# Batch 0's first projections, squares, rotations and sums placed inside the entry of a decoder kernel

**Profile.** The page is one execution under the profiler, slowest core; times in us unless marked ns, Lnnn a source line. Parts: engine busy times, 40 slices in busy tenths (PEclk is TensorE's granted clock), DMA queues, the critical chain, the costliest instruction groups (busy, mean ns, idle before and its releaser), DMA issues.

```text
span 933.2 us, 36495 instructions
## 1 busy us (share of the span) xinstructions
PE 888.9 (95%) x15804; PEld 613.4 (66%) x15804; DVE 748.1 (80%) x1558; ACT 564.4 (60%) x1033; POOL 468.7 (50%) x440
## 2 busy tenths in 40 slices
PE   8776899999999999999999999999999999999985
PEld 5632467677677677667667667767767667767764
DVE  4466888888888898898898888888888888888542
ACT  3323557667666656666666765765765766766652
POOL 0147546537536636636735735744744754654400
PEclk9789999999999999999999999999999999999997
DMA  5101102201202201202210211210211210210100
GB/s 166 52 0 42 42 2 79 79 3 43 80 11 82 77 4 41 81 26 67 77 32 24 73 47 54 66 42 25 67 54 36 66 42 25 67 43 2 48 9 11
DMA packets 27327, 44.07 MB, mean 47 GB/s; under 512 B 4480, under 2 KB 15936, under 8 KB 27168
## 3 DMA queue, kind: packets, MB, share of 16 engines
q1 hardware_dynamic: 26480, 41.49, 15.5%
q10 hardware_dynamic: 688, 0.25, 0.1%
HBM read 18.84 MB, written 0.52 MB: 21 GB/s over the span
## 4 chain that ended last, share of the span: by engine, by line
PE 90%; DVE 3%; issue 3%; ACT 2%; POOL 2%; DMA 0%; POOLq 0%; SPq 0%; DVEq 0%
PE front L777 27%; PE front L784 10%; PE back L863 9%; PE scores L807 8%; PE weighed L839 8%; PE back L891 6%; PE front L820 5%; PE back L850 4%; PE back L943 3%; PE scores L796 2%; PE back L870 2%; PE back L884 1%; PE back L876 1%; DVE rope_b L1163 1%; DVE rope L1159 1%
## 5 line engine op out<-in xcount | busy, mean ns | idle before, releaser
L1343 POOL TENSOR_TENSOR rope<-rope,rope_b 128x512 f32<-128x512 f32 x192 | 242.0, 1278 | 126.2 <-DVE rope_b L1163 126.1
L777 PE MATMUL front<-wqkv,xk 128*128 128x512 f32 x576 | 296.6, 611 | 9.2 <-DVE rope_b L1163 6.6
L1351 POOL TENSOR_TENSOR rope<-rope,rnorm 128x512 f32<-128x512 f32 x192 | 195.6, 1047 | 65.5 <-DVE rnorm L1186 65.5
L1010 ACT ACTIVATE sq<-front 128x512 f32<-128x512 f32 x192 | 114.4, 596 | 121.7 <-PE front L777 119.3
L1159 DVE TENSOR_TENSOR rope<-front,rot 128x512 f32<-128x512 f32 x192 | 132.4, 690 | 65.0 <-ACT sq L1010 63.7
L1027 ACT COPY qk_t<-front 128x512 f32<-128x512 f32 x192 | 108.1, 589 | 78.2 <-PE front L784 78.2
L1163 DVE TENSOR_TENSOR rope_b<-front,rot 128x512 f32<-128x512 f32 x192 | 130.5, 680 | 0.0
L777 PEld LDWEIGHTS front<-wqkv,xk 128*128 128x128 f32 x576 | 96.4, 191 | 51.0 <-issue 30.1
L1140 DVE TENSOR_REDUCE ssq<-sq 128x8 f32<-128x512 f32 x192 | 127.8, 676 | 0.7
L1364 POOL TENSOR_TENSOR rstd<-var,minus_half 128x2 f32<-128x2 f32 x24 | 17.0, 708 | 207.1 <-DVE var L1225 207.1
L784 PE MATMUL front<-ident,rope 128*128 128x128 f32 x768 | 111.9, 278 | 7.6 <-DVE rope_b L1163 3.2
(11 more groups left out here) (213 smaller groups left out, 1288.9 us busy)
## 6 DMA issues: line engine op xcount, KB each, us to landing
v_late<-v SPq DMA_DIRECT2D x48, 390.0 KB, 3.7
wqkv<-in_wqkv SPq DMA_DIRECT2D x36, 256.0 KB, 2.8
v_late<-v SPq DMA_DIRECT2D x24, 130.0 KB, 3.6
wo<-in_wo SPq DMA_DIRECT2D x6, 512.0 KB, 3.9
w<-in_w SPq DMA_DIRECT2D x6, 341.0 KB, 3.9
w<-in_w SPq DMA_DIRECT2D x6, 192.0 KB, 2.5
qk_scale<-in_qk_scale SPq DMA_DIRECT2D x6, 128.0 KB, 3.8
o_t<-in_x_nb SPq DMA_DIRECT2D x2, 256.0 KB, 3.9
```

What stands on the lines that cost most here:

```text
L777: mm(bank[:, :], xk[:, b, t * P:(t + 1) * P], wqkv[:, c * CH:(c + 1) * CH], start=True, stop=True).then_inc(s_proj, 1)
L1010: fn(sq[:, n % 4, :], bank_of("project", n)[:, :], ACT.Square).then_inc(s_sq, 1)
L1343: tt(ch, ch, rope_b[:, n % 4, :], ALU.add).then_inc(s_radd, 1)
L1351: tt(ch3, ch3, rnorm[:, t, c * HC:(c + 1) * HC].unsqueeze(2).broadcast_to([P, HC, DH]), ALU.mult).then_inc(s_rope, 1)
```

**Timings so far.**

| | before |
|---|---|
| median of 3 runs | 936.9 us (935.75 to 937.07) |
| the profiled execution's own time | 934.99 us |
| span of the profiled execution | 933.2 us |
| PE, matmul busy | 888.9 us (95%) |
| DVE busy | 748.1 us (80%) |
| ACT busy | 564.4 us (60%) |
| POOL busy | 468.7 us (50%) |

**Reference program.**

```python
# entry, first half: linear attention, residual, LayerNorm
x = _layernorm(x + attn(x))
# entry, second half: cross attention to the context, residual, LayerNorm
q = einsum('bqd,dh->bqh', x, Wq) + bq; k, v = (ctx @ Wk + bk), (ctx @ Wv + bv)
x = _layernorm(x + softmax(q k^T) v)
# six layers, then x = _layernorm(x + stack(x))
for i in range(6):
    q, k, v = split(shift_tokens(x) @ Wqkv[i], 3)        # 128 -> 3 x 1024
    q, k = l2norm(q) * qs, l2norm(k) * ks                # sums of squares per head
    q = q * cos * scale + rotate_half(q) * sin * scale   # k the same with 1 / scale
    k = k * cos / scale + rotate_half(k) * sin / scale
    x = local_attention(q, k, v) @ Wo[i] + x
    x = ffn_layer(shift_tokens(x)) + x
```

**Change tried.**

`step(0)` is no longer issued behind the entry. Its projections, squares, rotations and sums are called at fixed places within the entry's code of each engine, and the run of steps begins at 1. The rotations write `rope` and `rope_b` and the squares `sq`, so the entry's temporaries that lay there and are still alive move: `keys`, `values_e` and `y` to the buffers of the final LayerNorm, `ysq` and `yc` to a new one. The entry's own instructions keep their order.

```diff
@@ -184,8 +184,8 @@
             if PASSES - B <= i - lag < PASSES:
                 stage(i - lag)
 
-        def run(step):
-            for i in range(PASSES + LAST_LAG):
+        def run(step, begin=0):
+            for i in range(begin, PASSES + LAST_LAG):
                 step(i)
 
         def window(side, u):
@@ -235,9 +235,8 @@
         qk4 = qk_t[:, :, :, :].rearrange("p a c n -> p (a c n)").rearrange("p (g n) -> p g n", n=T)
         rope4 = rope[:, :, :].rearrange("p t (g n) -> p (t g) n", n=T)
         q_e, k_e, neg_q, neg_k = (qk4[:, i, :] for i in range(4))
-        v_e, masked, att, y = (rope4[:, i, :] for i in range(4))
+        v_e, masked, att = (rope4[:, i, :] for i in range(3))
         flat = lambda ap: ap[:, :, :].rearrange("p a n -> p (a n)")
-        keys, values_e, ysq, yc = flat(sq)[:, 0:T], flat(sq)[:, T:2 * T], flat(rope_b)[:, 0:T], flat(rope_b)[:, T:2 * T]
         soft = probs[:, :, :, :].rearrange("p h x k -> p (h x k)").rearrange("p (i k) -> p i k", k=N)
         soft_t = probs_t[:, :, :].rearrange("p h q -> p (h q)").rearrange("p (b n) -> p b n", n=2 * N)
         w_e = [o[:, 0, i * P:(i + 1) * P] for i in range(8)]
@@ -252,6 +251,9 @@
 
         evar, erstd = (sb(n, [P, 8]) for n in ("evar", "erstd"))
         fy, fsq, fxc = (sb(n, [P, B, N]) for n in ("fy", "fsq", "fxc"))
+        entry_sq = sb("entry_sq", [P, 2, T])
+        keys, values_e, y = (flat(t) for t in (fy, fsq, fxc))
+        ysq, yc = entry_sq[:, 0, :], entry_sq[:, 1, :]
         half = lambda ap, g: ap[:, g * CH:(g + 1) * CH]
         of = lambda ap, b: ap[:, b * N:(b + 1) * N]
 
@@ -303,7 +305,7 @@
             load(w_e[XK][0:DC, :], a["xwk"], e_ctx)
         C_LOADS = 3 * 16
 
-        def entry_tensor(pe):
+        def entry_tensor(pe, project):
             mm = nc.tensor.matmul
             done = lambda ins: ins.then_inc(e_pe, 1)
             act_did = lambda name: pe.wait_ge(e_act, E_ACT.index(name) + 1)
@@ -421,17 +423,21 @@
             entry_center(1)
             entry_weigh(2)
             entry_variance(1)
+            project(0, 0)
             entry_turn(3)
             entry_spread(1)
+            project(0, 1)
             entry_center(2)
             entry_weigh(3)
+            project(0, 2)
             entry_variance(2)
             entry_spread(2)
+            project(0, 3)
             entry_center(3)
             entry_variance(3)
             entry_spread(3)
 
-        def entry_scalar(act):
+        def entry_scalar(act, square):
             fn = nc.scalar.activation
             done = lambda ins: ins.then_inc(e_act, 1)
             pe_did = lambda name: act.wait_ge(e_pe, E_PE.index(name) + 1)
@@ -478,10 +484,13 @@
             keep_soft(2)
             keep_centered(1)
             keep_soft(3)
+            square(0, 0)
             keep_centered(2)
+            square(0, 1)
             keep_centered(3)
-
-        def entry_vector(dve):
+            square(0, 2)
+
+        def entry_vector(dve, rotate, sums):
             tt, tsc, stt = nc.vector.tensor_tensor, nc.vector.tensor_scalar, nc.vector.scalar_tensor_tensor
             done = lambda ins: ins.then_inc(e_dve, 1)
             pe_did = lambda name: dve.wait_ge(e_pe, E_PE.index(name) + 1)
@@ -581,11 +590,18 @@
             entry_var(1)
             add_x(2)
             entry_norm(1)
+            rotate(0, 0)
             entry_var(2)
             add_x(3)
+            rotate(0, 1)
             entry_norm(2)
+            sums(0, 0)
+            sums(0, 1)
             entry_var(3)
             entry_norm(3)
+            rotate(0, 2)
+            rotate(0, 3)
+            sums(0, 2)
 
         def rotation_table(pool, layer):
             nc.gpsimd.tensor_tensor(rot[:, layer % 2, :, :], rot_base[:, :, :], qk_scale[:, :].unsqueeze(1).broadcast_to([P, NT, 4 * DH]),
@@ -993,10 +1009,10 @@
                 go(turn_probs, i, 2, 3)
                 go(contract, i, 3)
 
-            entry_tensor(pe)
+            entry_tensor(pe, project)
             pe.wait_ge(s_const, C_LOADS)
             pe.wait_ge(s_zero, ZEROED)
-            run(step)
+            run(step, 1)
 
 
         @block.scalar
@@ -1125,9 +1141,9 @@
                 go(gelu_third, i, 3)
 
             entry_more_loads(act)
-            entry_scalar(act)
+            entry_scalar(act, square)
             act.wait_ge(s_zero, ZEROED)
-            run(step)
+            run(step, 1)
 
 
         @block.vector
@@ -1327,9 +1343,9 @@
                 go(add_feed, i, 3)
                 finish(final_sum, i, 3)
 
-            entry_vector(dve)
+            entry_vector(dve, rotate, sums)
             dve.wait_ge(s_const, C_LOADS)
-            run(step)
+            run(step, 1)
 
 
         @block.gpsimd
```

**Effect.**

| | before | after |
|---|---|---|
| median | 936.61 us (22 runs, 934.47 to 940.43) | 934.48 us (22 runs, 932.13 to 937.12) |
| the profiled execution's own time | 934.99 us | 934.33 us |
| its span | 933.2 us | 932.5 us |

What follows compares the result with a forecast made beforehand. It took a dependency chain, with no engine full, to bound the seam: at most 5.4 us won, less 2.9 us for batch 3's later norm, gives 2.5 us won and 934.4 us, in a range of 931.6 to 937.2 us.

Steps and rivals of the forecast that it cites:

- At most 5.4 us can be won: Seam between entry and stack: of 8.0 us, 2.6 us stay for two rotations behind batch 3's norm, leaving 5.4 us.
- the 8.0 us it started from: Kernel before: time from the end of batch 3's norm (57.79 us) to the end of pass 0's fourth rotation (65.78 us).
- Batch 1's norm slips by 0.4 us: Entry: batch 1's norm, ended at 51.10 us before, slips about 0.4 us behind projection 0; rotation 0 ends near 52.8 us.
- Projection 2 makes batch 2's variance 2.3 us late: Entry, TensorE: projection 2 waits for rotation 0 ahead of batch 2's variance, which starts near 53.7 instead of 51.35 us.
- Projection 3 costs batch 3 another 0.6 us: Entry: projection 3 waits behind rotation 1, another 0.6 us; batch 3's norm ends about 2.9 us later in all.
- TensorE, idle for longer before projection 4, may run two projections at the low clock, 1.5 us more: Before projection 4: two projections at the 0.61 clock or below, 1.5 us more; part of the strongest opposing case.
- the case that ends on the other side: Seam: hold-ups of batches 2 and 3 eat all 5.4 us, low clock adds 1.5 us; about 938.4 us, no own chance given.
- TensorE carries the shift to the end unchanged: After the seam: TensorE, 95% busy later, should pass the time won there on to the kernel's end unchanged.

**Why the prediction was right, and where it was not.**

The change starts the first four projections, rotations and sums of the layer stack while the entry's batches 2 and 3 are still on their way. In the entry, each batch is a chain that ends with its norm; below, times are counted from the start of batch 0's norm, in one profiled execution of each kernel. The prediction said 934.4 us (931.6 to 937.2) and the kernel took 934.48 us, 0.9973 of before (0.9963 to 0.9984). **The main cause of the gain is that rotation 3, which releases the bank of projection 4, ends earlier: 17.24 instead of 19.07 us, 1.83 us.** That it is the order and not the moved temporaries is shown by the kernel with the temporaries moved and the old order kept: 936.68 us, 0.9996 of before. That it is not merely two half-clock projections being hidden is shown by filling TensorE's waits with 22 small matmuls that nothing reads, in both orders: 0.9993 of before for the old order, 0.9969 for the new.

Point by point:

- *At most 5.4 us can be won, because two rotations stay behind batch 3's norm.* Right in its mechanism: after, rotations 2 and 3 take 2.5 us behind the norm (60.89 to 63.37 us of the execution). But the 8.0 us it started from held a loss that belongs to the clock and not to the order: with the clock held at 1.00 by those small matmuls, rotation 3 of the old order ended 1.2 us earlier (17.88 instead of 19.07).
- *Batch 1's norm slips by 0.4 us.* It did not slip: it ended 4.40 us behind the start of batch 0's norm, 4.39 before. Projection 0 delayed batch 3's transposes, while the matmuls that batch 1's norm needed next, those that spread its factor over the partitions, started as before (2.84 against 2.79 us).
- *Projection 2 makes batch 2's variance 2.3 us late.* It started 6.81 instead of 4.64 us from batch 0's norm, 2.17 us late. Right.
- *Projection 3 costs batch 3 another 0.6 us.* This is a step that failed: the mechanism was right, the size was not. Batch 3's norm ended at 14.7 instead of 11.1 us, 3.6 us late in all, so batch 3 lost 1.5 us more, not 0.6. Projection 3 stood with its whole 1.12 us ahead of the centering, so batch 3's variance started 3.3 us late; the last 0.3 us came from the matmuls that spread its factor, 1.10 instead of 0.78 us as the clock fell again. With batch 2's variance and batch 3's centering put ahead of the two projections, batch 3's norm and rotation 3 both ended 2.2 us earlier, and the kernel took 933.12 us.
- *TensorE, idle for longer before projection 4, may run two projections at the low clock, 1.5 us more.* This is the other step that failed. The prediction put this loss at nothing in its sum and kept it for the case that ends on the other side, and it came true all the same: the granted clock was 0.50 to 0.51 from 59 to 68 us and projection 4 took 2.06 instead of 1.14 us. From rotation 3 to GpSimd's first group of products with the norms the way took 13.75 instead of 12.56 us, so 1.2 of the 1.8 us was given back there in this execution. With the small matmuls in TensorE's waits it took 12.37 us.
- *TensorE carries the shift to the end unchanged.* About right: from that group on, 854.9 us remained before and 855.4 us after. In the kernels with small matmuls in the waits it was 856.3, 856.4 and 858.6 us, so there part of what the seam gave was lost again.

So the two terms that were off both take from the gain, and by the traces alone (30.99 against 31.63 us) the change is worth 0.6 us, not 2.5. The runs say 2.1 us between the medians, at least 1.5. The pair of traces understates it, as the profiled execution of before was a good one, 934.99 us where the median is 936.61, and that of after a usual one, 934.33 of 934.48. It also lost less to the clock: its mean granted clock was 0.986, where 34 further executions of that kernel have 0.9822 in the mean. The old order with the temporaries moved was profiled in an execution with 0.982, as the changed kernel was; there the clock was 0.50 from 59 to 65 us and GpSimd's group started at 32.19 us, so against that trace the change is worth 1.2 us.

The other 0.9 us of the 2.1 stay open. The clock as a whole does not seem to be it: its mean over the runs is 0.9822 in the old order and 0.9828 in the changed one, and a line through the 34 executions gives 0.5 us for each 0.001 of mean clock, which makes an estimate of 0.3 us. That the measured median lies within 0.1 us of the forecast is therefore partly luck: the direction and the chain were right, the sum behind the number was not.

Also open is why the kernel with projections 2 and 3 behind the whole entry took 935.76 us (0.9999 of before), although in its trace rotation 3 ended as early as in the changed kernel. Its mean granted clock over the runs was lower, 0.9803 against 0.9828. By the same 0.5 us for each 0.001, an estimate, that is 1.2 us more than the changed kernel, about the 1.3 us between the two medians. It points at the clock but doesn't prove it.

**What to carry to other kernels.**

When work of the next stage is put into the gaps of a latency chain, what it costs is set less by the engine's spare time than by the order of its queue. An instruction that waits (here a projection for its bank) holds up what stands behind it, so place it behind the chain's own next instruction: two such swaps brought batch 3's norm and rotation 3 2.2 us earlier. And count a gap that opens ahead of a TensorE stage as a loss of clock, not only as idle time.

**What the runs showed of the hardware.**

The spread between executions of one kernel, 3 to 6 us, partly starts in its first microseconds. The same four matmuls, the entry's queries and keys of the second half of the tokens, took 1.92 us in one execution and 3.19 us in another, and batch 0's norm, 38 us later, started at 46.13 and 47.84 us. After and the kernel with the buffers alone:

```profile
7.78 1.92 PE L325 MATMUL scores<-o_t,o 128*128 128x512 f32 x4
```

```profile
8.00 3.19 PE L325 MATMUL scores<-o_t,o 128*128 128x512 f32 x4
```

Over all eight traces (those of the kernel before, the changed one and the six experiments) the two follow each other: 1.92, 2.11, 2.17, 2.35, 2.69, 2.81, 2.84, 3.19 us go with norms that start at 46.13, 46.42, 46.48, 46.71, 47.03, 47.31, 47.32, 47.84 us. The Trainium skill, "TensorE: Matmul & The Clock Gate", section "What's actually happening", says that the number of matmuls that run at the low clock after a start differs from run to run. The durations agree with that: the four matmuls ahead of these took 3.78 us in all eight traces, and four of the same shape at 20.47 us of the changed kernel 1.95 us. The granted clock of the profile doesn't show it, as it reads 1.00 from 4 to 14 us in all eight, so the cause is argued and not shown.

The clock also fell where TensorE never stood still for long: in the changed kernel at 59 us, after gaps of at most 1.03 us, with TensorE busy 1.50 of the 3 us before. Filler matmuls kept it up where they ran, and in two of three kernels it fell behind them: to 0.71 between 95 and 100 us in one and to 0.58 from 68 to 72 us in another. In the third, the old order, it read 1.00 from 80 to 900 us.
